# Moving the scaling and shifting of the last LayerNorm from VectorE to GpSimd in a transformer layer

## The edit

Both operations on each pair of chunks are now emitted for GpSimd, and count on its semaphore `pl`. The shift waits for the scaling through that semaphore. The first matmul of a tail (`ln_rows_post`) also waits for the last GpSimd operation of the tail before it, which reads `ab2`.

```diff
-        def ln_rows_post(ab_, bb_):
+        def ln_rows_post(ab_, bb_, extra=()):
...
-                        deps=[ab_, war["psM"]], inc="pe")
+                        deps=[ab_, war["psM"]] + list(extra), inc="pe")
...
+            last_nts = [[]]
+
             def ln2_q_tail(st):
                 h, q, ab_, bb_ = st
-                be2, ae = ln_rows_post(ab_, bb_)
+                be2, ae = ln_rows_post(ab_, bb_, extra=last_nts[0])
...
-                    P.emit("vector",
-                           lambda e, mp=mp, q=q, h=h, sl=sl, a2b=a2b:
...
-                           deps=[ae, st_outst[sl],
-                                 war["astg"] if sl else None])
-                    nt = P.emit("vector",
+                    ml = P.emit("gpsimd",
+                                lambda e, mp=mp, q=q, h=h, sl=sl, a2b=a2b:
+                                    e.tensor_tensor(ost3[sl][:, :, :],
+                                                    acc3v[h][:, 2 * mp:2 * mp + 2,
+                                                             q * QT:(q + 1) * QT],
+                                                    a2b, ALU.mult),
+                                deps=[ae, st_outst[sl],
+                                      war["astg"] if sl else None], inc="pl")
+                    nt = P.emit("gpsimd",
                                 lambda e, sl=sl, b2b=b2b:
                                     e.tensor_tensor(ost3[sl][:, :, :],
                                                     ost3[sl][:, :, :],
                                                     b2b, ALU.add),
-                                deps=[be2], inc="dve")
+                                deps=[be2, ml], inc="pl")
                     nts[2 * mp] = nts[2 * mp + 1] = nt
+                    last_nts[0] = [nt]
```

## The program it belongs to

```python
def _layernorm(x, axis=-1, eps=1e-5):
    m = jnp.mean(x, axis=axis, keepdims=True)
    v = jnp.var(x, axis=axis, keepdims=True)
    return (x - m) / jnp.sqrt(v + eps)
...
    x = _layernorm(x + _L0_attn_ref(x, L0_attn_Wq, L0_attn_Wk, L0_attn_Wv, L0_attn_Wo, L0_attn_bo), axis=-1)
    x = _layernorm(x + _L0_ffn_ref(x, L0_ffn_Wr, L0_ffn_Wg, L0_ffn_Wu, L0_ffn_Wd, L0_ffn_Sg, L0_ffn_Su, L0_ffn_Sd), axis=-1)
```

## The kernel as it stood

| | before |
|---|---|
| time, median of 2 runs | 7162.02 us (6952.39 and 7371.66) |
| the profiled execution's own time | 6809.19 us |
| its span, slowest core | 6807.6 us |
| TensorE busy (matmul) | 6059.9 us, 89% |
| VectorE busy | 2515.2 us, 37% |
| ScalarE busy | 2608.0 us, 38% |
| GpSimd busy | 668.0 us, 10% |
| granted TensorE clock, mean | 0.940 |

### One profiled run, no edit

One profiled execution on the slowest core, in us unless ns is written; L12 is line 12 of the kernel. 1 busy time (PEld: TensorE's weight loads), 2 busy tenths in 40 slices (PEclk: granted clock), 3 DMA queues, 4 the chain that ended last, 5 costly groups with the idle time before them and its releaser, 6 DMA issues.

```text
span 6807.6 us, 78840 instructions; the slowest of 8 cores (6771.2 to 6807.6 us)
## 1 busy us (share of the span) xinstructions
PE 6059.9 (89%) x27000; PEld 2212.1 (32%) x27000; DVE 2515.2 (37%) x3438; ACT 2608.0 (38%) x2903; POOL 668.0 (10%) x659
## 2 busy tenths in 40 slices
PE   5888888898878888888889999999988999999996
PEld 2332233332322222222234444444433444444442
DVE  2333333333532222222434434443343334443445
ACT  2666656576267777777421111111122111111112
POOL 0000000000000000000001222222210222222221
PEclk8998989998889888999899999999999999999998
DMA  4000000100000000000111122221212222211111
GB/s 77 18 9 10 18 18 18 30 1 18 1 30 18 18 18 18 18 13 13 19 50 35 34 38 38 38 38 38 38 44 62 38 38 38 38 35 35 33 31 50
DMA packets 53590, 198.43 MB, mean 29 GB/s; under 512 B 5072, under 2 KB 27728, under 8 KB 36960
## 3 DMA queue, kind: packets, MB, share of 16 engines
q0 software_dynamic: 27648, 140.55, 11.2%
q1 hardware_dynamic: 25280, 44.46, 1.9%
q10 hardware_dynamic: 288, 8.39, 0.3%
HBM read 291.85 MB, written 37.88 MB: 48 GB/s over the span
## 4 chain that ended last, share of the span: by engine, by line
PE 66%; ACT 16%; DVE 7%; issue 6%; DMA 4%; DVEq 0%; ACTq 0%; SPq 0%; POOLq 0%
ACT pt L551 16%; PE psA L1197 15%; PE psS L1144 14%; PE psS L1131 11%; PE psS L528 4%; PE psA L563 4%; PE psV L1131 4%; PE psA L571 3%; PE psS L720 2%; PE psV L310 1%; PE psM L246 1%; DVE recipb L669 1%; DMA wbB<-scr 1%; PE psM L658 1%; PE psM L648 1%
## 5 line engine op out<-in xcount | busy, mean ns | idle before, releaser
L551 ACT ACTIVATE pt<-psS,biasb 128x1024 bf16<-128x1024 f32 x2048 | 2103.7, 1158 | 667.6 <-PE psS L536 631.5
L1152 ACT ACTIVATE sq<-psS 128x512 bf16<-128x512 f32 x432 | 257.9, 597 | 2282.6 <-PE psS L1131 2232.6
L528 PE MATMUL psS<-qtb,wbB 64*128 64x512 bf16 x2048 | 812.6, 402 | 198.3 <-ACT pt L551 86.3
L1158 DVE TENSOR_TENSOR abuf<-psS,sq 128x512 bf16<-128x512 f32 x576 | 398.3, 692 | 1583.8 <-PE psS L1144 1571.1
L563 PE MATMUL psA<-pt,wbA 128*65 128x512 bf16 x2048 | 873.8, 427 | 30.2 <-ACT pt L551 25.5
L536 PE MATMUL psS<-qtb,wbB 64*128 64x512 bf16 x2048 | 832.2, 412 | 0.0
L571 PE MATMUL psA<-pt,wbA 128*65 128x512 bf16 x2048 | 826.9, 404 | 0.0
L1169 POOL TENSOR_TENSOR abuf<-abuf,qtb 128x512 bf16<-128x512 bf16 x512 | 585.6, 1151 | 1588.6 <-DVE abuf L1158 1588.1
L1197 PE MATMUL psA<-abuf,wbB 128*128 128x512 bf16 x2304 | 560.2, 383 | 63.0 <-DVE abuf L1225 26.8
L1197 PE MATMUL psA<-abuf,wbA 128*128 128x512 bf16 x2304 | 546.5, 379 | 21.4 <-ACT abuf L1217 4.7
L528 PEld LDWEIGHTS psS<-qtb,wbB 64*128 64x128 bf16 x2048 | 187.3, 94 | 1158.7 <-issue 1158.6
(11 more groups left out here) (167 smaller groups left out, 5113.9 us busy)
## 6 DMA issues: line engine op xcount, KB each, us to landing
wbA<-moew POOLq DMA_DIRECT2D x54, 1024.0 KB, 7.6
wbB<-moew POOLq DMA_DIRECT2D x54, 1024.0 KB, 7.7
wbA<-attnw POOLq DMA_DIRECT2D x16, 768.0 KB, 7.0
scr<-wbA SPq DMA_DIRECT2D x8, 1040.0 KB, 4.3
xt<-xti POOLq DMA_DIRECT2D x8, 1024.0 KB, 8.9
scr<-wbB SPq DMA_DIRECT2D x8, 1024.0 KB, 3.8
out<-astg SPq DMA_DIRECT2D x16, 512.0 KB, 2.7
wbA<-scr SPq DMA_DIRECT2D x56, 130.0 KB, 2.1
```

The lines of the kernel that those rows point to most:

```text
L528: e.matmul(psS[sl][:, 0:QT], kt_v[0:64, j * 128:(j + 1) * 128], qtb[0:64, sl_q * QT:(sl_q + 1) * QT], start=True, stop=True),
L551: e.activation(pt[:, sl * E2:(sl + 1) * E2], psS[j % 2][:, 0:E2], AF.Exp, bias=biasb[:, sl_q:sl_q + 1]),
L1158: e.tensor_tensor(abuf[:, hb + fc * QT:hb + (fc + 1) * QT], up[:, uo:uo + QT], sq[:, :], ALU.mult),
```

## Expected

TensorE was taken to bound the expert stage, except around the eight tails, where VectorE is a serial link. The terms -20 - 12 + 6.7 + 2 = -23 us, 0.3%, went with a forecast of 7140 us, range 6800 to 7210.

## Measured

Run time stayed within half a per cent, down by 0.29%.

| | before | after |
|---|---|---|
| median of all timed executions | 7235.37 us (36) | 7269.94 us (37) |
| lowest | 6807.81 us | 6788.3 us |
| ratio after / before, undisturbed executions | | 0.9971 [0.9961, 0.998] |
| the profiled execution's own time | 6809.19 us | 6788.61 us |
| its span, slowest core | 6807.6 us | 6787.1 us |

The account below looks back on a forecast made before the run.

Parts of the forecast that it names:

- The middle term: Four tails in the middle: freeing VectorE gives back 5 us of each tail's 11.7 us, -20 us in all.
- The term of -12 us: Three tails near the end, before the last: freeing VectorE gives back 4 us each, -12 us in all.
- The last two terms: End of kernel: last row's matmul waits for the GpSimd tail before, about +2 us; the bare last tail grows 6.7 us.
- the four steps: Before the last tail: the steps from the GpSimd tail's end, put at 6788.1 us, to the first scaling.
- The way to the other side: f32 output costs GpSimd more, or both engines slow each other: 28 us a tail, end 25 to 35 us later.

## Afterwards

### Why the prediction was right in its difference and wrong in its time

In this part, a step is the time from the start of one tail's spreading matmul to that of the next: steps 1 to 3 lie between the four tails of the half that finishes first, step 4 is the rest of the expert stage behind the fourth tail, steps 5 to 7 lie between the last four tails, and step 8 runs from the last one to the end.

- **The time.** The prediction gave 7140 us and a range of 6800 to 7210; the median came out at 7269.94. The step that failed is the basis of the absolute number: it took the level from two timed executions, 6952.39 and 7371.66 us. Over 37 executions after the change, the times go from 6788.3 to 7547.57, ten of them lie below the range and nineteen above it. The 36 of the kernel before have a median of 7235.37, above the range too. The range was too narrow for a spread that the change has nothing to do with.
- **The difference.** Predicted were -23 us, 0.3%; measured is a ratio of 0.9971 [0.9961, 0.998], which is about 20 us. From the first tail to the end the kernel took 1765.6 us in place of 1782.0, -16.3 us; the rest lies ahead of the changed code and is not explained. That the total came so close is partly luck, as the terms below show.
- **The main cause.** In the four tails of the half that finishes first, the scaling and shifting had kept VectorE from the hidden features of the next weight pair, so that TensorE ran out of free PSUM banks and stood still: 0.3, 2.2, 10.9 and 3.9 us behind the four tails, and not at all after the change. With only these four tails moved to GpSimd, the stretch took 1765.4 us, as much as with all eight; with only the last four moved it took 1791.8, 9.8 us more than before. The gain is thus in the middle of the kernel. The two halves do not add up, though (-16.6 and +9.8 alone, -16.3 together): what the late steps take depends on the clock and on the meeting of VectorE and GpSimd, both of which shift with what came before.
- **The middle term, -20 us as four times 5.** The sum was right (-20.0) by luck, for its parts were 0.0, 1.2, 11.9 and 6.9 us on the core that was read, and 3.2, 1.4, 12.0 and 5.2 on another whose clock fell elsewhere. The first tail had been hidden nearly in full, since TensorE's next matmuls ran at the 1.2 GHz level (3.60 us for eight in place of 1.9) and it waited only 0.30 us for VectorE. The third had been held 6.25 us by a store beside a weight load: with that load put behind the tail, and the tail still on VectorE, the step fell from 48.8 to 42.0 us; with the tail on GpSimd it is 36.9. The prediction did not see this store.
- **The term of -12 us for three tails near the end.** It was sized at nearly twice what came: -6.9 us in two steps (-3.4 and -3.5). For the third, step 7, the forecast was -4 us here and +2 us for a wait (below), and it grew by 2.7. The statistics rows now start as soon as their sums are there, but run beside GpSimd's tail, and two of their operations take 2.42 in place of 0.68 us. With one operand of these read from PSUM they took 0.68 again, yet the step between the second and third late tail got only 0.5 us shorter (26.94 against 27.48) and the whole stretch 1.9 us, as the matmuls then met the low clock for longer. So this collision is shown, and what it costs in time is not a fixed sum: the clock takes back a part of a saved wait.
- **The last two terms, +2 us ahead of the last tail and +6.7 us for the last tail itself.** Steps 7 and 8 grew by 2.7 and 7.9 us. The mechanism was as forecast: the last spreading matmul waits 15.3 us for the GpSimd tail before, and the last tail is bare. With the last tail alone back on VectorE the end stretch fell from 28.65 to 20.18 us and the sum to 1757.1. The size of a tail was too small: it was put at 18.4 us, eight times 2.3, and the last one took 20.3, 8.6 more than on VectorE. One operation was cheaper (2.12 us), but GpSimd also issues two of the stores itself, 0.75 us each after 0.62 us of waiting, and the prediction counted nothing for this. The +2 does not follow exactly from its own rows either: 6788.1 us and the 3.7 us of the four steps make 6791.8, 1.2 us behind 6790.56.
- **The way to the other side, 3.5 us an operation.** It did not happen: GpSimd took 2.12 us with f32 output, less than the 2.3 that were estimated from its 512-wide bf16 product. That both engines slow each other did happen, but for few operations, and GpSimd's longest took 2.56 us.
- The Trainium skill, GPSIMD Engine Reference, section Key points, says that GpSimd shares its SBUF interfaces with VectorE and contends with VectorE instructions that have two SBUF inputs or run in a 2-port mode. The trace agrees: two of the rows' three two-input operations went from 0.68 to 2.42 us beside a GpSimd tail in the last steps, and with one input from PSUM stayed at 0.68. The third, a row times itself, took 0.68 and 0.89 us in the same two quarters, and 2.14 us with only the second half's tails moved; the runs do not show why it was spared in the first case. The same page, section Engine selection, calls GpSimd about twice as slow for elementwise work with two inputs; here it is 2.12 against 1.23 us, 1.7 times.

What stays open: why the step behind the first of the last four tails takes 40.7, 43.3, 44.1 or 47.3 us by kernel was traced to where the low clock falls, but no run controls the clock by itself. Why the code ahead of the first tail ran some 4 us shorter is not known.

### What to carry to other kernels

Move an operation to a slower idle engine where the faster one feeds TensorE behind it, and leave it where nothing follows: here the steps of the middle tails got 20 us shorter and the last tail cost 8.5. With the last tail left on VectorE, the stretch was 8.5 us shorter than with all eight moved. Look for stores on which a busy engine waits, and for loads issued at the same time, before counting the operations themselves. Do not price every instance of a repeated stage alike: whether a delay reaches TensorE depends on how many PSUM banks it can still fill and at which clock it fills them. Count also what the new engine does besides: here two stores that GpSimd issues itself took 2.7 us of a tail of 20.3.

### What the runs showed that was not expected

- The trace from the first tail to the end repeats within 0.5 us from core to core, while the point at which it starts moves by over 30 us (4992.63 us on core 0 and 5025.64 on core 6 of one execution). A stretch between two marks resolves differences that the time of the whole kernel can't.
- GpSimd is slowed by the collision as well: some of its operations took up to 2.56 in place of 2.12 us while VectorE's two-input rows ran.
- A VectorE conversion with one SBUF input (the last of the rows) takes 0.41 us where GpSimd runs no elementwise operation. With the rows reading PSUM it came earlier, beside a running GpSimd operation, and took 1.37 us; in the kernel with only the second half's tails moved it took 2.63. So an operation with one SBUF input can be held up too.
